# TensorE issues the state sums in front of an even pair's spreads instead of behind them

**Trace summary.** One profiled execution on the slowest core, in us unless ns is written; L12 is line 12 of the kernel. 1 busy time (PEld: TensorE's weight loads), 2 busy tenths in 40 slices (PEclk: granted clock), 3 DMA queues, 4 the chain that ended last, 5 costly groups with the idle time before them and its releaser, 6 DMA issues. The chain is left out here.

```text
span 334.1 us, 3215 instructions; the slowest of 8 cores (328.6 to 334.1 us)
## 1 busy us (share of the span) xinstructions
PE 264.4 (79%) x945; PEld 91.4 (27%) x945; DVE 240.3 (72%) x350; ACT 119.2 (36%) x209; POOL 138.1 (41%) x76
## 2 busy tenths in 40 slices
PE   0679989659669888989998798989898992469692
PEld 0433231424222222223222222322232230125242
DVE  4063238460059999898999989799989999733893
ACT  1241000254635532632374345236332340015260
POOL 2000000000207977695588668657947662300000
PEclk9999999698996977876597969579777587556785
DMA  7990000000000000000000000000000000000001
GB/s 175 284 267 16 0 2 1 0 1 0 0 0 0 2 0 1 0 2 0 1 2 0 1 0 2 0 0 2 1 0 1 2 0 0 0 0 0 1 2 47
DMA packets 4800, 6.79 MB, mean 20 GB/s; under 512 B 2288, under 2 KB 2416, under 8 KB 4784
## 3 DMA queue, kind: packets, MB, share of 16 engines
q1 hardware_dynamic: 3968, 5.08, 5.2%
q10 hardware_dynamic: 816, 1.51, 1.9%
HBM read 6.20 MB, written 0.39 MB: 20 GB/s over the span
## 5 line engine op out<-in xcount | busy, mean ns | idle before, releaser
L494 PE MATMUL psum<-delta,pick 32*128 32x512 f32 x192 | 96.0, 778 | 0.0
L382 ACT ACTIVATE psum<-psum,a_neg 128x512 f32<-128x512 f32 x96 | 60.8, 661 | 92.8 <-PE psum L494 92.6
L494 PE MATMUL psum<-du,pick 32*128 32x512 f32 x192 | 79.1, 820 | 17.8 <-DVE states L845 17.6
L845 DVE TENSOR_TENSOR states<-psum,b_all 128x1024 f32<-128x1024 f32 x48 | 58.2, 1212 | 27.9 <-PE psum L494 22.0
L278 POOL TENSOR_TENSOR y_part<-states,c_all 128x1024 f32<-128x1024 f32 x24 | 56.5, 2354 | 37.1 <-DVE states L862 37.1
L278 POOL TENSOR_TENSOR y_part<-gamma,c_all 128x1024 f32<-128x1024 f32 x24 | 56.5, 2354 | 22.9 <-DVE gamma L862 22.9
L862 DVE TENSOR_TENSOR_SCAN states<-psum,states 128x512 f32<-128x512 f32 x48 | 57.8, 1246 | 0.0
L494 PE MATMUL psum<-y_part,ssm_weights 128*32 128x512 f32 x192 | 41.0, 885 | 10.2 <-POOL y_part L278 10.2
L264 POOL TENSOR_TENSOR delta<-delta,soft 128x512 f32<-128x512 f32 x6 | 7.6, 1271 | 92.5 <-ACT soft L364 92.5
L494 PEld LDWEIGHTS psum<-delta,pick 32*128 32x128 f32 x192 | 27.4, 224 | 44.2 <-issue 43.9
L862 DVE TENSOR_TENSOR_SCAN gamma<-psum,gamma,states 128x512 f32<-128x512 f32 x32 | 39.2, 1266 | 0.0
(11 more groups left out here) (122 smaller groups left out, 245.7 us busy)
## 6 DMA issues: line engine op xcount, KB each, us to landing
gamma<-in_gamma_t SPq DMA_DIRECT2D x8, 512.0 KB, 16.1
ssm_weights<-in_pack_ssm ACTq DMA_DIRECT2D x1, 964.0 KB, 9.3
ffn_weights<-in_pack_ffn ACTq DMA_DIRECT2D x1, 385.5 KB, 11.3
x_t<-in_x_t SPq DMA_DIRECT2D x1, 256.0 KB, 4.8
out<-x_rms SPq DMA_DIRECT2D x1, 256.0 KB, 2.7
mix_weights<-in_pack_mix SPq DMA_DIRECT2D x1, 224.5 KB, 9.9
resid<-in_txt ACTq DMA_DIRECT2D x1, 128.0 KB, 3.4
out<-x_rms SPq DMA_DIRECT2D x1, 128.0 KB, 2.8
```

Of the source, the lines that this page charges most:

```text
L382: a.activation(o[:, :], o[:, :], ACT.Exp, scale=a_neg[:, n:n + 1]).then_inc(decay_done, 1)
L494: return t_.matmul(o, lhsT, rhs, start=start, stop=stop, **kw)
L845: v.tensor_tensor(drive[:, J % 3, :, :], psum[:, DU_BANK:DU_BANK + 2, :], b_all[:, u % 2, :].rearrange("p (o t) -> p o t", o=1).to_broadca ...
```

**Starting point.**

- device time, median of 3 runs: 337.21 us (336.97 to 337.64)
- the profiled execution, time and span: 335.91 us, span 334.1 us
- spans of the 8 cores: 328.6 to 334.1 us
- mean granted TensorE clock of the 8 cores: 0.79 to 0.816
- PE busy (TensorE matmuls): 264.4 us, 79%
- DVE busy (VectorE): 240.3 us, 72%
- POOL busy (GpSimd): 138.1 us, 41%
- ACT busy (ScalarE): 119.2 us, 36%
- state sums on TensorE: 192 records, mean 885 ns
- products, line 845: 48, mean 1212 ns
- C products on GpSimd, line 278: 48, mean 2354 ns

**Computes.**

```python
h = tok_mixer(x);  h = concatenate([h, txt], axis=1)        # 1536 tokens x 64
# per direction, on rmsnorm(layernorm(h)); D_INNER 128, D_STATE 16
delta = softplus(dt @ dt_w.T + dt_b)
dA    = exp(einsum('bld,dn->lbdn', delta, -exp(A_log)))
dBu   = einsum('bld,bln,bld->lbdn', delta, Bm, xc)
h_t   = dA_t * h_{t-1} + dBu_t                              # scan over tokens
y     = einsum('lbdn,bln->bld', hs, Cm) + xc * Dp
out   = (y * silu(z)) @ out_proj.T
# forward + backward direction, residual, then layernorm and the routed FFN
```

**Change tried.** In each step the block of `add_state` calls is moved from behind the spreads to in front of them. Nothing else is changed; the waits of each instruction stay the same.

```diff
             for J in range(END):
                 u, j = divmod(J, PAIRS)
+                if J % 2 == 0 and J > 0:
+                    for k in (J - 2, J - 1):
+                        for i in range(2):
+                            add_state(k, i)
                 if J + 2 < END:
                     for i in range(2):
                         spread_delta(J + 2, i)
                         if J + 3 < END:
                             spread_du(J + 3, i)
-                if J % 2 == 0 and J > 0:
-                    for k in (J - 2, J - 1):
-                        for i in range(2):
-                            add_state(k, i)
                 if u + 1 < NU:
                     if j == 0:
                         raw_delta(u + 1)
```

**Estimate beforehand.** VectorE sets the pace; its about 12 us idle from 96 to 275 us bounds the gain. Winning 3 us at products and 1.5 to 2 at output additions, losing 1, nets about 3.7: 333.5 us, range 330.5 to 337.2.

**Outcome.** Slower: a run takes 0.66% more time than it did.

The changed kernel takes 339.94 us (median of 20 runs) against 337.09 us for the kernel before (median of 20 runs). The ratio of times is 1.0066, 95% interval 1.0037 to 1.0094: about 2.2 us slower. The ratios here leave out the runs in which the cores of one die ran slower at a lower clock, while the medians count all runs, so the two can differ a little. The forecast was 333.5 us, with a range up to 337.2.

What follows compares the result with a forecast made beforehand.

Steps and rivals of the forecast that it cites:

- the sums fit into the hole ahead of the du spreads: Before an even pair's du spreads TensorE idles 2.3 us waiting for VectorE; 1.93 us of sums fit even at lower clock.
- the waits behind the skip addition go, worth 3 us: VectorE's product waits behind the skip addition, 0.76 us in the one shown, should go: estimated 3 us of 5.7.
- four output waits shorten by half a microsecond each: VectorE's waits ahead of four output additions each shrink about half a microsecond: 1.5 to 2 us of 4.8.
- the hold for the skip addition costs about 1 us: In a unit's third pair, sums wait for the skip addition; spreads start up to 1 us late; 1 us lost over five units.
- The named rival: Skip addition or late GpSimd product holds sums, then du spreads: 0.25 us at 23 even pairs, about 343 us; slower 0.10.
- so the sums leave the stretch in which TensorE is late: Sums moved into TensorE's hole before even pairs' du spreads no longer delay later spreads, so 3 and 1.5 to 2 us go.

**Why the prediction was wrong.**

Pairs are counted from 0 in a unit, so the third pair's step is the one of pair 2, and "product 6" is VectorE's multiplication by B for pair 6. Waits are VectorE's, in us per core, means over the 8 cores of one profiled execution. The C rows are the matmul for the next unit's C; it needs ScalarE's copy of B. The output addition adds a unit's projection to the result, and its wait is the output wait.

**The main cause.** The kernel got 0.66% slower because of the sums of a unit's third pair's step. With these alone put back behind the spreads the kernel took 336.97 us, against 336.64 us for the kernel before; with only these in front it took 342.83 us. In their old place they filled a wait: behind that step's spreads TensorE issues the C rows. With the sums moved ahead of the spreads TensorE stood in front of the C rows for 8.6 us in five units (0.9 to 1.4 us before), and the following spreads, in the same queue, went late: in the first unit, where no skip addition can hold the sums, product 6 waited 0.88 us, against 0.00 before. In the kernel with only the third pair's sums in front this is the whole loss: with its C rows issued one step later it took 333.29 us, level with the 333.06 us of the old order with later C rows.

In the complete changed kernel it is open how much of the slowdown comes by this path. The later C rows weren't tried there, and the profiles show little of it in the loop. From the first product to the end of the fifth unit, in which all C rows are issued, the changed kernel took 152.6 us and the one with the third pair's sums put back 152.5 (before: 151.3). In the last unit, up to its product 6, it was 23.3 and 22.8 (22.5), and behind that 65.3 and 62.6 (64.5). In this last stretch the two kernels issue the same instructions, at a granted clock (290 to 330 us) of 0.67 and 0.76 on core 5. What sets the clock there wasn't isolated.

**That the sums fit into the hole ahead of the du spreads: right in two steps of four.** In a unit's first and fifth pair's step the sums now precede the du spreads for products 3 and 7, which waited 0.88 and 0.00 us, against 0.74 and 0.06 before. In the third pair's step they opened the wait told above. In the seventh's they come right behind the projection, and there they don't fit: with the output addition made one pair later, which uncovers the step, product 1 waited 7.76 us with the new order of sums and 1.78 us with the old.

**That the waits behind the skip addition go, worth 3 us: right in kind, over-sized.** They fell from 2.37 to 0.42 us, by 1.95 us. The 0.42 us left are of the first unit, which has no skip addition; in the other five they fell from 1.87 us to nothing, 0.37 us in a unit. The only one shown for the estimate of 3 us was 0.76 us, on the slowest core.

**That four output waits shorten by half a microsecond each: wrong in sign.** They rose from 2.85 to 6.07 us. The projection in front of them ran at the lower clock more often. Before, 6 of 32 projections (four units on 8 cores) took 1.97 us and nearly all others 1.10; after, 22 of 32. The output waits of the kernel before were 2.0 to 2.1 us behind its six slow projections and 0.2 to 0.8 behind those of 1.10 us. On core 1, in the second unit, the granted clock over the projection was 1.00 before and 0.50 after:

```profile
150.50:151.50 1.00, 1.00 (x10) 0.93 (x9) 0.43 (x1) 1.00 (x2) 0.49 (x1) 1.00 0.00 0
```

```profile
149.60:151.40 1.80, 1.80 (x9) 1.74 (x8) 0.15 (x1) 0.41 (x1) 1.57 (x1) 0.50 0.00 0
```

The columns are the stretch, its length, the busy time of TensorE, its weight loads, VectorE, ScalarE and GpSimd, the granted clock, and two of the DMA. The mean clock over the whole span hardly moved (0.806 and 0.802, mean of 8 cores), so it is the place of the low stretches that changed. The sum took the clock as something that only scales durations, not as something whose place shifts with the order. Why the low stretches fall on these projections wasn't isolated.

**That the hold for the skip addition costs about 1 us: right in size, not in place.** The last unit's product 5 waited 0.8 us longer on average; in the other units that follow another it waited 0.00. TensorE's own hold was 0.4 to 0.5 us in units two to five, and in the last 1.6 us on six of the 8 cores.

**The named rival (sums held by GpSimd or by the skip addition, 343 us): not the cause.** It forecast slower, and slower it was, but mainly not by what held the sums. With the C rows later, moving the third pair's sums in front, so that the skip addition holds them, cost 0.23 us in the medians, which is within the noise. In the complete kernel this hold is the 0.8 us in the last unit.

**The step that failed** is "so the sums leave the stretch in which TensorE is late". Only the instructions that the sums delay were costed; what they cover was not, and neither was what comes late in their new place. It failed in two places. At the third pair the sums had covered a wait for ScalarE, a term that the forecast lacked: product 6 of the first five units waited 1.3 us more, and with this move alone the kernel lost 5.3 us. At a unit's end the forecast had 1.5 to 2 us won at the output additions, and 3.2 us were lost there: the largest error of the sum. Against the forecast of -3.7 us the waits came out at -1.95 (product 4), -0.87 (products 1 to 3), +3.2 (output additions), +0.9 (product 5) and +1.05 (product 6), together +2.3 us, and the loop 2.0 us longer.

The moves don't add up: the third pair's alone cost 5.3 us, the other three together nothing (ratio 0.9993, 0.9960 to 1.0026), all four 2.2 us. In the kernel with the other three, 2.7 us less wait at products 1 to 4 met 4.0 us more at the output additions, its loop was 1.4 us longer than before, and the stretch behind it 1.9 us shorter.

The Trainium skill, page "TensorE: Matmul & The Clock Gate", section "Step-by-step: what each phase is for", says that matmuls stay in program order and only weight loads are pulled ahead. By that rule a C row that waits holds every spread behind it, and the trace agrees: in the changed kernel's first unit, on core 2, spreads free at 111.47 us started at about 113.5 us, behind C rows that waited until 111.66.

**What to carry to other kernels.**

Before work is moved forward in an in-order queue, look at the instruction that followed it. If that one waits for another engine, the work was a filler, and its move opens the wait. Ask this for each place where a loop issues the block: here, by the times, three of four places were neutral together and the slowdown came with the fourth, the third pair's. If the waiting instruction has slack, move that one instead: issuing the C rows one step later made the kernel before 1.25% faster (ratio 0.9875), and made the order of the sums there indifferent.

**What the runs showed of the hardware that was not expected.**

- Where TensorE's clock is low in a loop depends on the order of the work. In both kernels with later C rows all 32 projections in units two to five took 1.10 or 1.11 us, and the output waits were 1.15 and 0.97 us; with the third pair's sums put back alone, all took 1.97 us, and the waits were 6.86 us. The work is the same, and the mean clock was 0.812 and 0.819 in the first two and 0.808 in the third. Each is one profiled execution on 8 cores.
- The order in the loop goes with another clock in the code behind it, too: 0.67 in the changed kernel and 0.76 with the third pair's sums put back, from 290 to 330 us, and 2.7 us between them from product 6 of the last unit to the end.
- A wait taken away can be worth more than its length, or nothing. In the kernel before, making the output addition later removed 2.85 us of waits and gained 6.5 us (330.12 us against 336.64), the fastest kernel of all here, as VectorE's other waits in the loop fell too, from 8.07 to 6.38 us, and its loop shortened by 5.4 us. In the changed kernel the same edit removed 6.07 us, and 5.75 us of waits came back at product 1.
